# A message-passing layer in which 16 of 403 edge groups write their message rows one by one

**Trace summary.** One profiled execution on the slowest core, in us unless ns is written; L12 is line 12 of the kernel. 1 busy time (PEld: TensorE's weight loads), 2 busy tenths in 40 slices (PEclk: granted clock), 3 DMA queues, 4 the chain that ended last, 5 costly groups with the idle time before them and its releaser, 6 DMA issues.

```text
span 1873.1 us, 42475 instructions
## 1 busy us (share of the span) xinstructions
PE 1618.8 (86%) x13326; PEld 1297.7 (69%) x13326; DVE 1395.1 (74%) x4381; ACT 1040.4 (56%) x2211; POOL 1070.0 (57%) x929
## 2 busy tenths in 40 slices
PE   8888888888888888888888788889999999878797
PEld 5666666676666666666767666777778778766686
DVE  5577777776667777777768577788898888766786
ACT  2566666666566666666666556555555455456122
POOL 2355555555555555555655555756767676756552
PEclk9899999999999999999999899999999999998898
DMA  6444444444444444444544444878888888764897
GB/s 193 130 128 132 134 132 134 132 133 132 131 133 130 136 130 132 136 134 130 146 122 136 122 130 133 260 222 267 268 272 264 267 247 259 244 199 126 322 369 235
DMA packets 135506, 336.23 MB, mean 180 GB/s; under 512 B 36506, under 2 KB 69565, under 8 KB 129016
## 3 DMA queue, kind: packets, MB, share of 16 engines
q0 software_dynamic: 53184, 225.39, 37.6%
q1 hardware_dynamic: 81028, 104.05, 21.0%
q10 hardware_dynamic: 1076, 4.09, 0.9%
HBM read 213.48 MB, written 119.91 MB: 178 GB/s over the span
## 4 chain that ended last, share of the span: by engine, by line
PE 55%; another core or an unknown queue 13%; DVE 12%; ACT 8%; issue 8%; DMA 2%; POOL 1%; DVEq 0%; ACTq 0%; POOLq 0%
PE HH L561 14%; PE MS L570 11%; PE PBk L591 8%; PE PA L591 8%; PE RK L604 5%; ACT stg L888 4%; DVE M L1054 3%; ACT hT L837 3%; DMA gbuf<-region,idx 2%; DVE OH L1179 2%; PE PA L604 2%; PE RK L684 2%; DVE pos L1059 1%; PE CK L629 1%
## 5 line engine op out<-in xcount | busy, mean ns | idle before, releaser
L1348 POOL DMA_INDIRECT region<-stg,dest x806 | 931.2, 1155 | 697.0 <-ACT stg L888 500.1
L561 PE MATMUL HH<-eab,pw 128*128 128x512 f32 x806 | 467.2, 663 | 137.0 <-ACT hT L837 111.0
L570 PEld LDWEIGHTS MS<-W,hT 128*128 128x128 f32 x3224 | 500.7, 198 | 87.0 <-issue 77.6
L570 PE MATMUL MS<-W,hT 128*128 128x64 f32 x3224 | 530.3, 266 | 4.3 <-issue 3.5
L1054 DVE TENSOR_SCALAR M<-pos_of,pos 128x384 bf16<-128x384 int16 x1612 | 429.9, 318 | 0.1
L1059 DVE TENSOR_REDUCE pos<-RK 128x4 f32<-128x200 f32 x403 | 147.1, 365 | 371.0 <-remote 254.3
L888 ACT ACTIVATE stg<-PA 120x585 bf16<-120x585 f32 x403 | 264.2, 656 | 220.8 <-PE PA L591 127.7
L591 PE MATMUL PA<-Z,M 128*128 128x195 bf16 x2418 | 330.8, 257 | 45.1 <-ACT stg L888 40.0
L591 PE MATMUL PBk<-Z,M 128*128 128x195 bf16 x2418 | 346.2, 252 | 14.9 <-ACT stg L888 9.5
L591 PEld LDWEIGHTS PA<-Z,M 128*128 128x128 bf16 x2418 | 225.3, 108 | 174.3 <-issue 153.8
L888 ACT ACTIVATE stg<-PBk 120x585 bf16<-120x585 f32 x403 | 265.0, 657 | 126.4 <-PE PBk L591 86.0
(11 more groups left out here) (214 smaller groups left out, 1542.5 us busy)
## 6 DMA issues: line engine op xcount, KB each, us to landing
eab<-in_ea SPq DMA_DIRECT2D x201, 256.0 KB
kb<-keyd SPq DMA_DIRECT2D x201, 128.0 KB
pw<-ptab SPq DMA_DIRECT2D x403, 32.0 KB
region<-stg,dest POOLq DMA_INDIRECT x806
gbuf<-in_xt ACTq DMA_DIRECT2D x6, 422.5 KB
ptab<-OH SPq DMA_DIRECT2D x7, 256.0 KB, 2.4
gbuf<-region,idx POOLq DMA_INDIRECT x98
eab<-in_xt SPq DMA_DIRECT2D x12, 130.0 KB
```

The costliest lines, as they stand in the source:

```text
L561: e.matmul(HH[:, :], pw[:, q % 4, :], eab[:, c % NB, at_q:at_q + GE], start=True, stop=True).then_inc(s_h, 1)
L570: ins = e.matmul(MS[:, o:o + D], hT[:, q % 2, 128 * j:128 * j + 128], W[:, W_1B:W_1B + D], start=True, stop=True)
L1348: e.indirect_dma_start(lines[s], bass.IndirectOffsetOnAxis(ap=dest[:, g:g + 1], axis=0), stw[:, g % NS, :], None).then_inc(s_sc[g % NS], 16)
```

**Old kernel.**

| what | value |
|---|---|
| median of 3 runs | 1862.47 us (1859.44 to 1876.5) |
| the profiled execution | 1875.04 us, span 1873.1 us |
| TensorE matmul | 1618.8 us, 86% |
| TensorE weight load | 1297.7 us, 69% |
| VectorE | 1395.1 us, 74% |
| ScalarE | 1040.4 us, 56% |
| GpSimd | 1070.0 us, 57% |
| mean granted clock of TensorE | 0.95 |
| DMA | 336.23 MB, mean 180 GB/s |

**Computes.**

```python
row, col = (edge_index[0], edge_index[1])            # 206250 edges, 6250 nodes; the edges come ordered by col (dst)
msg = jnp.concatenate([src_node_features[col], edge_attr], axis=1)     # 64 + 64
h = jax.nn.relu(msg @ W1a.T + b1a)                   # 128
h = h @ W1b.T + b1b                                  # 64
sums = jax.ops.segment_sum(h, row, num_segments=n_nodes)
counts = jax.ops.segment_sum(jnp.ones((h.shape[0],), h.dtype), row, num_segments=n_nodes)
agg = sums / jnp.maximum(counts, 1.0)[:, None]
z = jnp.concatenate([src_node_features, agg], axis=1)
z = jax.nn.relu(z @ W2a.T + b2a)
z = z @ W2b.T + b2b
out = jnp.concatenate([z, src_node_features], axis=1) @ Wr.T + br
# result: layernorm(x + out)
```

**Modification.** Sixteen even quads, two in each of the blocks 1 to 8 (14 apart), skip the permutation. The ranking gives each of their messages its own line number (a larger number on the diagonal of one matrix, two further rows of another that carry the class's start split in a high and a low part), VectorE writes it straight to `line` as an integer, and GpSimd scatters the four tiles of Z with four indirect DMAs of 128 lines of 392 bytes each. In the counts such a quad takes single lines (unit 1) and no runs of three. The block's chain has 17 links instead of 13 in those blocks. Z has five buffers of a pair of quads instead of two, and its lines are padded to 196 elements. `PERM[q]` counts the permuted quads before q and replaces q in the semaphore counts. Some selection matrices and counts are kept in float16 instead of bf16.

```diff
-TRASH = (ZROW[0] + 1) * RUN[0]
+TRASH = -(-(ZROW[0] + 1) * RUN[0] // 256) * 256
...
-ROWS = [-(-(TRASH + NROT * 128) // k) * k for k in RUN]
+ROWS = [-(-(TRASH + NROT * 128 + 2 * 256 * CL // R) // k) * k for k in RUN]
...
+FAR = 524288.0
+SPARE = R * (TRASH + NROT * 128)
+DK0, DSTEP, DN, DBLOCKS = (2, 3), 14, 2, range(1, 9)
+DIRECT = [q for b in DBLOCKS for q in range(BQ * b + DK0[b % 2], BQ * b + DK0[b % 2] + DSTEP * DN, DSTEP)]
+DSLOT = {q: d for d, q in enumerate(DIRECT)}
+PERM = [0]
+for q in range(NQ):
+    PERM.append(PERM[-1] + (q not in DSLOT))
+DWIDE = 2 * (max(DK0) + DSTEP * DN)
+NZ = 5
+CHAIN = [0]
+for b in range(NBK):
+    CHAIN.append(CHAIN[-1] + (17 if b in DBLOCKS else 13))
+assert all(q % 2 == 0 for q in DIRECT) and R * max(ROWS) < FAR - 512 and R * TRASH < 256 * 2048 // 2
 MAGIC = 12582912.0
 EPS = 1e-5
...
-        Z = sb("Z", [128, 2, 8, 3, PART], bf16)
+        Zl = sb("Zl", [128, NZ, 8, LINE], bf16)
+        Z = Zl[:, :, :, 0:3 * PART].rearrange("p z j (k f) -> p z j k f", k=3)
+        Zw = Zl[:, :, :, :].bitcast(i32)
...
+        def every(rows, b):
+            k = 2 * DK0[b % 2]
+            return rows[:, k:k + 2 * DSTEP * DN].rearrange("p (i s) -> p i s", i=DN)[:, :, 0:2]
+
+        def parts(low):
+            return Vd[:, :, 32 * low:32 * low + DN].rearrange("p g i -> p i g")
+
+        def direct_in(b):
+            return b in DBLOCKS
+
+        def pattern(b):
+            return b % 2 if direct_in(b) else 2
+
...
+                for u in range(2):
+                    e.memset(every(unit[:, u, :], u), 1.0)
...
+        def landed(z, before):
+            return 64 * len([q for q in DIRECT if q < before and q // 2 % NZ == z])
...
+                            for g in range(2 if direct_in(b) else 0):
+                                last = e.matmul(RK[64:104, Q_OFT + CL * g:Q_OFT + CL * g + CL], Vd[:, g, :], identh[:, :],
+                                                start=True, stop=True)
...
                             b, k = q // BQ, q % BQ
-                            e.matmul(RK[:, 0:4 * CL], trib[:, :], OC[:, q % OCN, :, :].rearrange("p t c -> p (t c)"),
+                            d = DSLOT.get(q)
...
-                            last = e.matmul(RK[:, 0:4 * CL], sel[:, k:k + 1].to_broadcast([128, 128]),
+                            own = (sel[:, 2, k:k + 1] if d is None else
+                                   seld[:, b % 2, (k - DK0[b % 2]) // DSTEP:(k - DK0[b % 2]) // DSTEP + 1])
+                            last = e.matmul(RK[:, 0:4 * CL], own.to_broadcast([128, 128]),
...
-                        if 0 <= q < NQ:
...
-                        if m >= 2:
-                            e.wait_ge(s_pB, 2 * m - 2)
+                        if m >= NZ:
+                            e.wait_ge(s_pB, PERM[2 * (m - NZ) + 2])
+                            if landed(m % NZ, 2 * m):
...
-                        if 0 <= 2 * m - 2 < NQ:
+                        if 0 <= 2 * m - 2 < NQ and 2 * m - 2 not in DSLOT:
                             permute(2 * m - 2, 0, even)
                             permute(2 * m - 2, 1, even)
...
+                        at_q = pos[:, q % 16, :] if q not in DSLOT else line[:, DSLOT[q], :]
...
                     def chain_runs(b):
-                        link(e.tensor_tensor(at[:, :], run_in[:, b % 2, :], wide[:, :], ALU.subtract))
+                        u, now = b % 2, slice(0, BG)
+                        link(e.tensor_tensor(at[:, now], run_in[:, b % 2, :], wide[:, :], ALU.subtract))
                         after_link()
-                        link(e.scalar_tensor_tensor(dd[:, 1, :], at[:, :], float(R * CAP[seg(b)]), dd[:, 0, :], ALU.is_lt, ALU.mult))
+                        if direct_in(b):
+                            of = C_DIRECT + 2 * seg(b)
+                            link(e.tensor_tensor(every(dd[:, 0, :], u), every(at, u),
+                                                 C[0:CL, None, of:of + 2].to_broadcast([CL, DN, 2]), ALU.add))
+                            after_link()
+                        link(e.scalar_tensor_tensor(dd[:, 1, now], at[:, now], float(R * CAP[seg(b)]), dd[:, 0, now],
+                                                    ALU.is_lt, ALU.mult))
                         after_link()
-                        link(e.scalar_tensor_tensor(dd[:, 2, :], run_in[:, b % 2, :], 0.0, dd[:, 1, :], ALU.is_gt, ALU.mult))
+                        link(e.scalar_tensor_tensor(dd[:, 2, now], run_in[:, b % 2, :], 0.0, dd[:, 1, now], ALU.is_gt, ALU.mult))
+                        if direct_in(b):
+                            after_link()
+                            link(e.tensor_scalar(parts(0), every(dd[:, 2, :], u), 1.0 / 256, None, ALU.mult))
+                            after_link()
...
+                        if direct_in(b):
+                            link(e.tensor_copy(BS[64:104, b % 2, :, :, :], RK[64:104, Q_OFT:Q_OFT + 2 * CL].rearrange(
+                                "p (g c) -> p g c", g=2)[:, :, None, :].to_broadcast([40, 2, 2, CL])))
...
-                        if 0 <= 2 * m - 2 < NQ:
+                        even = 0 <= 2 * m - 2 < NQ and 2 * m - 2 not in DSLOT
+                        if even:
                             places(2 * m - 2, 0)
                         if f is not None:
                             low(2 * f)
-                        if 0 <= 2 * m - 2 < NQ:
+                        if even:
                             places(2 * m - 2, 1)
...
+                    made = [0]
+
+                    def then(ins):
+                        made[0] += 1
+                        ins.then_inc(s_sel, 1)
+                        e.wait_ge(s_sel, made[0])
+
+                    then(e.tensor_copy(sel[:, :, :], C[:, None, C_SEL:C_SEL + BQ].to_broadcast([128, 3, BQ])))
+                    for u in range(2):
+                        of_direct = slice(DK0[u], DK0[u] + DSTEP * (DN - 1) + 1, DSTEP)
+                        of_const = slice(C_SEL + DK0[u], C_SEL + DK0[u] + DSTEP * (DN - 1) + 1, DSTEP)
+                        then(e.tensor_scalar(sel[32:32 + BQ, u, of_direct], C[32:32 + BQ, of_const], float(R), None, ALU.mult))
+                        then(e.tensor_copy(seld[32:32 + BQ, u, :], C[32:32 + BQ, of_const]))
+                        then(e.tensor_scalar(seld[64:96, u, :], ident[64:96, 64:64 + DN], ident[64:96, 64 + DN:65 + DN],
+                                             256.0, ALU.add, ALU.mult))
+                        then(e.tensor_copy(seld[96:128, u, :], ident[96:128, 96:96 + DN]))
+                    then(e.tensor_copy(identh[:, :], ident[0:CL, 0:CL]))
...
-                    for g in range(2 * NQ):
-                        q, h = g // 2, g % 2
+                    for q, h in itertools.product(range(NQ), range(2)):
                         s = seg(q // BQ)
-                        e.wait_ge((s_eA, s_eB)[h], q + 1)
                         if h == 0 and q % 4 == 0:
                             e.wait_ge(s_tail, 2 * (q // 4) + 2)
-                        e.indirect_dma_start(lines[s], bass.IndirectOffsetOnAxis(ap=dest[:, g:g + 1], axis=0),
-                                             stw[:, g % NS, :], None).then_inc(s_sc[g % NS], 16)
+                        if q in DSLOT:
+                            if h == 0:
+                                e.wait_ge(s_dst, q + 1)
+                                e.wait_ge(s_l, q + 1)
+                            for t in (2 * h, 2 * h + 1):
+                                e.indirect_dma_start(lines[s], bass.IndirectOffsetOnAxis(
+                                    ap=line[:, DSLOT[q], t:t + 1], axis=0), Zw[:, q // 2 % NZ, 4 * (q % 2) + t, :],
+                                    None).then_inc(s_dr[q // 2 % NZ], 16)
+                        else:
+                            g = 2 * PERM[q] + h
+                            e.wait_ge((s_eA, s_eB)[h], PERM[q] + 1)
+                            e.indirect_dma_start(lines[s], bass.IndirectOffsetOnAxis(
+                                ap=dest[:, 2 * q + h:2 * q + h + 1], axis=0), stw[:, g % NS, :],
+                                None).then_inc(s_sc[g % NS], 16)
                         for s in range(NSEG):
                             r = q - TABLES[s] - 4
                             if h == 1 and 0 <= r < TAIL[s]:
@@ -1359,7 +1464,9 @@
                             c = gather_at[q]
...
+                                for z in range(NZ):
+                                    e.wait_ge(s_dr[z], landed(z, BQ * SEGB[1]))
```

More of the change, by code:

```diff
@@ L1 @@
+import itertools
 import numpy as np
@@ L50 @@
 CQ = 2
+PATTERNS = 11
 PARTS = 5
-LINKS = 13
 COPIES = 2
@@ L106, in program @@
         trib = sb("trib", [128, 128], bf16)
+        tribd = sb("tribd", [128, 128], bf16)
         oneb = sb("oneb", [128, 128], bf16)
         tri50 = sb("tri50", [CL, 64], bf16)
-        sel = sb("sel", [128, BQ], bf16)
+        sel = sb("sel", [128, 3, BQ], f16)
+        seld = sb("seld", [128, 2, DN], f16)
+        unit = sb("unit", [CL, 3, DWIDE])
```

(52 more changed lines are left out.)

59 lines of the change are left out of this document (32 added, 27 removed).

**Forecast.** The prediction took no engine as full and the chain from TensorE to ScalarE and VectorE and back as the bound. From 1862.5 us it took 17 us for cut work and added 6 us for chain links: 1852 us, range 1838 to 1866.

**After the run.**

| | median | profiled span |
|---|---|---|
| before | 1861.1 us (10 runs) | 1873.1 us |
| after | 1907.73 us (10 runs) | 1913.7 us |

A forecast was written before the change was run, and what follows sets the result against it.

The forecast's parts named there:

- The extra scatters fit into GpSimd's idle time: Blocks 1 to 8: each direct quad costs GpSimd 2.8 us more, absorbed by its 1.7 us idle a quad; priced at nothing.
- The cut products, builds and evictions give 17 us: Direct quads: dropped permutation work is 23% of the chain, 1.07 us a quad, so 16 quads give 17 us.
- The longer chain costs 6 us: Blocks 1 to 8: four more VectorE links and two small products, some 1.5 us a block, half seen, 6 us in all.
- Five message buffers and start-up give nothing: Message buffers lift a wait the rows hardly show, credited nothing; start-up memsets grow in idle time.
- The strongest way to a slower kernel: Single-row descriptors put GpSimd behind, evictions wait for staging slots: about 1876 us; slower by over 1% given chance 0.08.

**Why the prediction was wrong.**

The forecast was 1852 us with a range of 1838 to 1866 us; 1907.73 us was measured. The main cause of the slowdown is the 32 indirect DMAs that GpSimd issues more: the 16 direct quads (those that skip the permutation) take 64 scatters of single lines in place of 32 of runs. Adding 32 scatters to the unchanged kernel, at the same 16 quads and with all other work kept, took 1896.17 us beside 1865.42 us, a ratio of 1.0216 where the change has 1.0272, with intervals that overlap (1.0145 to 1.0287 and 1.0217 to 1.0327). That is 1.26 us an issue.

- **"The extra scatters fit into GpSimd's idle time": this step failed, and it decided the result.** The prediction set 2.8 us more for each direct quad against GpSimd's idle time and put the cost at nothing. GpSimd did idle 345 us in 203 quads, and its own time was indeed mostly absorbed: two writes of 1357 ns in place of the two added scatters cost only 0.48% (0.12 to 0.85). But an indirect issue does more than occupy GpSimd. In the traces TensorE's semaphore updates come late while issues follow one another, and most arrive together behind the run: the longest delay in a run is 2.4 us in the mean for runs of four in the kernel before, and 5.3 to 6.7 us for the runs of six to eight in the changed kernel; from 150 to 1180 us the kernel before has 2 of that length, the changed one 17. VectorE, ScalarE and TensorE itself then wait. With the two scatters added and nothing else there were 16 such runs, with 5.3 us in the mean. Idle time of the engine was the wrong measure for the price of its work.
- **"The cut products, builds and evictions give 17 us": this step failed too.** With that work alone left out, the kernel took 1835.78 us beside 1835.59 us (ratio 1.0018, 0.9974 to 1.0061, so at most 5 us of gain). The prediction multiplied the 23% that these lines have in the chain that ended last by the share of quads, as if what is removed from the chain shortened it. Why nothing came of it is not settled: another path as long may stand beside the removed work, and the granted clock was also a little lower in that run (0.954 against 0.961 over the whole run), which may have taken some of it.
- **"The longer chain costs 6 us": not seen.** With all of the change but the direct quads, links and small products included, the kernel took 1833.49 us beside 1835.59 us (ratio 0.9947 to 1.0025).
- **"Five message buffers and start-up give nothing": right.** With these alone, without direct quads and added links, the kernel took 1857.71 us beside 1865.42 us, a ratio of 0.9933 to 1.0015.
- **The strongest way to a slower kernel** was rightly looked for at GpSimd, but as evictions that wait for staging slots because of more descriptors, with 1876 us. The direction was right and the mechanism was not: extra scatters of 8 rows cost as much as those of 120 (ratios 1.0302 and 1.0216, with intervals that overlap), and the waits that end late are those for TensorE's semaphores. The chance of 0.08 for it was too low.
- **The clock adds to it, and the prediction had no term for it.** Behind a long wait TensorE runs at 1.2 GHz (after one of 3.43 us, from 832.4 to 839.2 us of the trace); a pair of message products took 0.58 us there instead of 0.36 us. The mean granted clock from 180 to 1180 us was 0.95 before and 0.91 after. It follows from the waits and is not the first cause: with all products kept and two scatters added at each of the 16 quads it fell as well, over the whole run to 0.945 beside 0.955. The Trainium skill, page "TensorE: Matmul & The Clock Gate", section "HAM oscillation — how this bites in real kernels", describes this pattern of a TensorE that waits between bursts of work and starts each one at half rate; the wait of 3.43 us and the products of 0.58 us behind it agree.

The parts add up within their intervals: two added scatters (1.0216), the work left out (1.0018) and the rest of the change with its chain (0.9986) multiply to 1.022, beside 1.0272 measured.

Two things stay open. The first is by what path in the chip an indirect issue of GpSimd delays TensorE's updates: the records show that the updates are late, and added issues alone bring longer delays and the loss, but not what lies between. The ends of the products are modelled in the profile, so it can't tell either whether a product's last write is late or only its update. The second is whether the number of issues sets the loss or the length of the runs that they make. Spreading the scatters of the changed kernel over three places took 1888.58 us (ratio 1.0156, 1.0091 to 1.022, against 1.0272), and 32 added scatters cost the unchanged kernel about the same one at a time (1.0193, 1.0124 to 1.0261) as two together (1.0216). But neither edit kept the runs short: 10 and 9 runs of six or more issues were left, against 2 before and 16 or 17 in the kernels with all of them together.

**What to carry to other kernels.**

Count the indirect DMAs of GpSimd as a cost of their own, in this kernel 1.1 to 1.8 us each by the medians whatever the rows, even when the engine has idle time; a layout that needs twice as many of them to save matrix work has to earn that back. Before a saving is priced by its share of the chain of waits, ask what else lasts as long as the turn: a run that leaves out that work alone shows it, and here there was no gain to be measured. When two engines that wait for different products of TensorE start within the same half microsecond, look at what a third engine did just before.

**What the runs showed of the hardware.**

- TensorE's semaphore updates come late and bunched during unbroken indirect issues of GpSimd: in the changed kernel a product that ended at 826.96 us had its update at 832.15 us, and its reader started at 832.17 us. The updates of ScalarE and VectorE that the same trace has, about two in three, follow by 8 to 13 ns.
- The time that an indirect issue takes on GpSimd hardly depends on its rows: 1151 ns for 120 rows of 1176 bytes, 1024 ns for 8 rows, 1044 ns for 128 rows of 392 bytes. The Trainium skill, page "DMA: Bandwidth & Descriptors", section "Anatomy of one DMA — SWDGE (gpsimd) path", says of descriptor generation that "You can emit a lot of descriptors before the incremental cost shows up"; these three durations agree. The same 120 rows took 1285 ns in the kernel that adds them one at a time, so one and the same issue varies as much from kernel to kernel.
- A write of 1500 floats in each of 128 partitions takes GpSimd 1357 ns and costs the kernel far less than an indirect issue of 1151 ns: 0.48% against 2.16% for 32 of them.
